# Swapping the writers of the second scan's inputs, and reordering the last sums, transposes and stores

**Trace summary.** The page is one execution under the profiler, slowest core; times in us unless marked ns, Lnnn a source line. Parts: engine busy times, 40 slices in busy tenths (PEclk is TensorE's granted clock), DMA queues, the critical chain, the costliest instruction groups (busy, mean ns, idle before and its releaser), DMA issues.

```text
span 109.1 us, 4019 instructions; the slowest of 8 cores (108.4 to 109.1 us)
## 1 busy us (share of the span) xinstructions
PE 100.6 (92%) x1629; PEld 81.2 (74%) x1629; DVE 71.6 (66%) x183; ACT 62.5 (57%) x129; POOL 43.7 (40%) x60
## 2 busy tenths in 40 slices
PE   6999999999999979999999999999988999799860
PEld 6788776778788867867977878485967789469750
DVE  0454934836779669666665749787646778789950
ACT  5053389487762736878477668837363474972230
POOL 8941095903031456320303067530423045283810
PEclk9999999999999999999999999999999999999996
DMA  2742202423420033000440144221300000000045
GB/s 71 167 111 65 90 0 66 142 53 84 131 66 9 15 97 109 2 6 0 116 126 12 22 107 124 53 62 52 91 8 0 9 3 0 0 3 0 6 128 160
DMA packets 11042, 6.45 MB, mean 59 GB/s; under 512 B 2372, under 2 KB 10791, under 8 KB 11024
## 3 DMA queue, kind: packets, MB, share of 16 engines
q1 hardware_dynamic: 10064, 5.71, 19.2%
q10 hardware_dynamic: 960, 0.49, 1.8%
HBM read 1.36 MB, written 0.79 MB: 20 GB/s over the span
## 4 chain that ended last, share of the span: by engine, by line
PE 64%; DMA 10%; ACT 8%; SPq 5%; DVE 5%; issue 4%; POOL 1%; POOLq 0%; ACTq 0%; DVEq 0%
PE v_ps L528 8%; PE op_ps L552 7%; PE qt_ps L515 7%; DMA v_sb<-v_tok 6%; PE score_ps L505 5%; PE scan_ps L656 5%; PE job_ps L598 5%; SPq L470 5%; PE pt_ps L539 4%; DMA by_token<-in_x 4%; PE op_ps L576 4%; ACT state L889 3%; PE score_ps L656 3%; PE scan_ps L598 2%; PE qt_ps L562 2%
## 5 line engine op out<-in xcount | busy, mean ns | idle before, releaser
L1252 POOL TENSOR_TENSOR probs<-probs,mx 128x480 f32<-128x480 f32 (+1 forms) x17 | 16.0, 944 | 46.9 <-DVE mx L1023 46.9
L1010 DVE TENSOR_TENSOR probs<-score_ps,fixed_in 128x480 f32<-128x480 f32 (+1 forms) x17 | 10.6, 622 | 8.0 <-PE score_ps L505 8.0
L844 ACT ACTIVATE v_tok<-v_ps 120x512 f32<-120x512 f32 (+1 forms) x12 | 7.2, 597 | 9.7 <-PE v_ps L528 8.1
L528 PE MATMUL v_ps<-weights,xw 99*120 99x256 f32 (+1 forms) x48 | 12.6, 385 | 0.0
L835 ACT ACTIVATE q_sb<-qt_ps 128x256 f32<-128x256 f32 x16 | 6.1, 383 | 10.0 <-PE qt_ps L515 9.9
L515 PE MATMUL qt_ps<-xp,weights 99*128 99x128 f32 x64 | 11.0, 294 | 0.0
L1023 DVE TENSOR_REDUCE mx<-probs 128x8 f32<-128x480 f32 (+1 forms) x17 | 10.6, 622 | 0.5
L830 ACT ACTIVATE probs<-probs 128x480 f32<-128x480 f32 (+1 forms) x17 | 9.8, 576 | 1.8 <-POOL probs L1252 1.8
L505 PE MATMUL score_ps<-k_bd,q_sb 64*32 64x120 f32 x512 | 10.4, 270 | 0.1
L552 PE MATMUL op_ps<-v_sb,pt_sb 128*32 128x66 f32 x480 | 10.1, 224 | 0.4 <-DVE x L1043 0.2
L552 PEld LDWEIGHTS op_ps<-v_sb,pt_sb 128*32 128x32 f32 x480 | 7.7, 108 | 3.6 <-issue 3.1
(11 more groups left out here) (151 smaller groups left out, 202.4 us busy)
## 6 DMA issues: line engine op xcount, KB each, us to landing
v_sb<-v_tok SPq DMA_DIRECT2D x24, 123.8 KB, 2.6
v_sb<-v_tok SPq DMA_DIRECT2D x8, 82.5 KB
out<-by_token SPq DMA_DIRECT2D x3, 192.0 KB, 2.6
by_token<-in_x SPq DMA_DIRECT2D x1, 384.0 KB, 3.1
v_sb<-v_tok SPq DMA_DIRECT2D x8, 41.2 KB
weights<-in_weights SPq DMA_DIRECT2D x1, 198.0 KB
by_token<-in_x ACTq DMA_DIRECT2D x1, 192.0 KB, 3.1
by_token<-in_x SPq DMA_DIRECT2D x1, 192.0 KB, 4.2
```

The source lines that it names most:

```text
L528: done = nc.tensor.matmul(dst, xw[:, g % 2, 2 * pair + t, 0:KC * (r1 - r0)], wv.rearrange("c (j e d) -> c e j d", e=2, d=depth), start=Tru ...
L1010: nc.vector.tensor_tensor(by_bank(probs[:, s % 2, heads_of(g), 0:NK], g), scores_of(g), by_bank(mask[:, heads_of(g)], g), ALU.add)\
L1252: nc.gpsimd.tensor_tensor(scores, scores, mx[:, s % 2, heads_of(g)].unsqueeze(2).broadcast_to(list(scores.shape)), ALU.subtract)\
```

**Timings so far.**

| what | us |
| --- | --- |
| median of 3 runs | 111.09 |
| the profiled execution's own time | 111.01 |
| its span, slowest core | 109.1 (cores 108.4 to 109.1) |
| granted TensorE clock, mean of the span | 0.99 to 1.00 |
| scale and bias of the second norm ready (L1087 ends) | 91.52 |
| last sum of the second scan ends (L1100) | 101.81 |
| GpSimd's part of `own` of the second image ends (L1299) | 102.96 |
| VectorE's two sums of the late diagonal parts (L1114) | 102.73 to 104.25 |
| last tile transposes (L680), then copy by ScalarE (L930) | 104.66 to 105.21, 105.25 to 105.74 |
| last copy of the first image, by VectorE (L1124) | 105.58 to 106.14 |

**Task.**

```python
def s6_scan(x, A, Bv, Cv, Dv, res_scale):
    # h_t = h_{t-1} @ A + Bv * x_t ; y_t = Cv*h_t + (Dv + res)*x_t
y_h = scan over H, for every column     # called columns in the kernel
y_v = scan over W, for every row        # called rows
diag_p, anti_p = scans of the two diagonals, added only on their own pixels
x = x + (y_h + y_v + diag_map + anti_map)     # scans of _gn(x)
```

**Patch.** For the second image ScalarE now writes the columns' part of the scan's inputs and VectorE the rows' part; the first image keeps the old division. In the tail GpSimd sums both halves of the first image one after the other, ahead of its sums for the second image. TensorE opens the tiles in PSUM after the second scan's first piece instead of after its last, then does the first image's transposes ahead of each half's products of the rows, and the transposes of `own` last. VectorE copies the first image's second half ahead of its tile copy, and the store of that half is issued ahead of the tiles'.

```diff
@@ sync
             store(0)
+            store(1)
             sp.wait_ge(tiles_copied[0], 1)
             sp.dma_start(*tiles_to_store(0)).then_inc(stored, 16)
-            store(1)
@@ tensor
             for p in range(len(PIECES[1])):
                 scan_product(1, p)
-            pe.wait_ge(averaged2, 1)
-            open_tiles(0)
-            pe.wait_ge(scan_add[0], len(PIECES[0]))
-            open_tiles(1)
+                if p == 0:
+                    pe.wait_ge(averaged2, 1)
+                    open_tiles(0)
+                    pe.wait_ge(scan_add[0], len(PIECES[0]))
+                    open_tiles(1)
+            out_transposes(0)
             out_rows(0)
+            out_transposes(1)
+            out_rows(1)
             out_own(0)
-            out_transposes(0)
-            out_rows(1)
             out_own(1)
-            out_transposes(1)
@@ scalar, scan_inputs
-                nc.scalar.activation(rows(i, t0, t1).rearrange("c w h -> c h w"), tokens[:, :, t0:t1], ACT.Identity, bias=b_bv[:, i, :], scale=s_bv[:, i, :])\
-                    .then_inc(in_act[i], 1)
+                if i == 0:
+                    dst, src = rows(i, t0, t1).rearrange("c w h -> c h w"), tokens[:, :, t0:t1]
+                else:
+                    dst, src = columns(i, t0, t1), tokens[:, t0:t1]
+                nc.scalar.activation(dst, src, ACT.Identity, bias=b_bv[:, i, :], scale=s_bv[:, i, :]).then_inc(in_act[i], 1)
@@ vector, scan_inputs
-                nc.vector.tensor_scalar(columns(i, t0, t1), tokens[:, t0:t1], mean2[:, i, :], s_bv[:, i, :], ALU.subtract, ALU.mult)\
-                    .then_inc(in_dve[i], 1)
+                if i == 0:
+                    dst, src = columns(i, t0, t1), tokens[:, t0:t1]
+                else:
+                    dst, src = rows(i, t0, t1).rearrange("c w h -> c h w"), tokens[:, :, t0:t1]
+                nc.vector.tensor_scalar(dst, src, mean2[:, i, :], s_bv[:, i, :], ALU.subtract, ALU.mult).then_inc(in_dve[i], 1)
@@ vector, tail
+            out_copy(1)
             tiles_copy()
-            out_copy(1)
@@ gpsimd, tail
             finish(0)
+            finish(1)
             add_down(1, 0)
             add_down(1, 1)
             pool.wait_ge(down_pool[1], 2)
             pool.wait_ge(line_terms[1], 1)
             add_lines(1, weighed_lines[:, 1], *LINE_CHUNKS[0])
-            finish(1)
```

**Estimate beforehand.** The second scan's start and what follows its last sum were taken to set the end. Savings of 0.65 us and 0.7 or 0.8, together 1.4 to 1.5, take 111.05 to about 109.6 us, within 108.8 to 110.5.

**Effect.** Run time went down by 0.78%.

The kernel after the change takes 110.35 us (median of 5 runs, 110.13 to 110.53) against 111.09 before; the ratio is 0.9922, 95% interval 0.9902 to 0.9942, that is 0.6 to 1.1 us less. The profiled execution took 110.28 us, its slowest core's span is 108.5 us.

What follows compares the result with a forecast made beforehand.

Steps and rivals of the forecast that it cites:

- the exchange of the writers: Start of second scan: with ScalarE writing columns and VectorE rows, the third sum starts near 94.2 instead of 94.84, 0.65 us less.
- TensorE's program order at the end: Tail after the scan's last sum: the new order needs 3.6 us instead of 4.3, another 0.7 or 0.8 us off.
- the old order held the first image's second half behind GpSimd's late sum: Old tail: this half waited for GpSimd's late sum, VectorE's copy ending at 106.14, 4.3 us after the last sum.
- VectorE's two late sums of the diagonals: Tail: VectorE's late diagonal sums end in time, at 103.6 at the latest.
- VectorE writes transposed rows as fast as columns: Second scan's inputs: if this holds, all inputs are there by 93.5 us.
- the way to the slower side: Second scan's start: VectorE pays 1.3 ns an element, scan 0.6 us late, store contention eats the tail's gain; 111.5 us.
- ScalarE's term: Second scan's inputs: ScalarE writes its three groups of columns in about 1.5 us, by 93.1.
- the gain is carried to the scan's last sum: Second scan: product and sum alternate without slack, so 0.65 us carries to the last sum, 101.8 becoming about 101.15.
- I leave its latency unchanged: Last store: a tile store issued near 104.7 instead of 106.16, taking as long after its issue as before.

**Why the prediction was right in direction and too large in size.**

The forecast was 109.6 us, 1.4 to 1.5 us less, within 108.8 to 110.5. Measured were 110.35 against 111.09 us, ratio 0.9922, so the way and the range held, and the gain is little more than half of what was added up. By stages it is 0.72 us at the end, 0.37 us from the exchange of the writers, and 0.22 us given back behind the last issue.

**Main cause of the gain: TensorE's program order at the end.** From the scan's last sum to the issue of the last store the kernel needed 4.35 us before and 3.63 after, 0.72 less; the forecast was 0.7 to 0.8. With only the tail changed the stage is 3.63 too, and with only the writers changed it stays 4.35. The pieces: with the first image's first transposes put back behind the first batch of the rows' products the stage is 3.96, so doing them while TensorE waits for the last sum gives 0.33. The other 0.39 have no run for each part; the traces give 0.33 for the wait for GpSimd's sum of the diagonals, which is gone as the tiles come last (the first tiles began 1.16 us after the products of the rows, where 0.83 is enough), and 0.07 for a last copy of 0.49 us on ScalarE in place of 0.56 on VectorE.

**A step of the reasoning that was wrong without harm:** the prediction said that the old order held the first image's second half behind GpSimd's late sum. It did not. That sum ended at 104.20, the transposes that read it began at 105.05, and with GpSimd's sum alone moved ahead in the old kernel the stage stayed at 4.35 us. TensorE's own queue held that half. The early sum is only what lets the transposes stand before the tiles. It also took VectorE's two late sums of the diagonals out of the way: the forecast had them end by 103.6, and they ended at 102.78.

**The exchange of the writers: right mechanism, term over-sized.** Forecast was 0.65 us off the scan, on the assumption that VectorE writes transposed rows as fast as columns. Measured were 0.37 us: from the scale to the third sum 3.60 us became 3.23, in the kernel with both parts and in the one with the writers alone. The assumption failed. VectorE's write of 384 elements took 480 ns as columns and 646 as rows, 256 elements 410 and 521: 0.43 ns an element more. With VectorE's rows written untransposed (wrong inputs for the rows' scans) the third sum came at 3.01 us. That is 0.22 of the missing 0.28 us. The other 0.06 are mostly the forecast's rounding: it had all inputs in at 93.5, where VectorE's columns had ended at 93.55, 2.32 us after the scale's start; the untransposed rows ended 2.32 us after it too, and the third sum started 0.69 us later. The exchange still pays, because ScalarE pays more than twice as much for the transposition: its 384 elements fell from 1,054 ns to 696, 0.93 ns an element. So the way to the slower side, in which VectorE pays as much as ScalarE and the scan starts 0.6 us late, did not come. ScalarE's term was sized too small as well: its three writes of columns were put at 1.5 us, after its reads of states, and took 1.81. That cost nothing, since ScalarE was through at 93.35 and VectorE at 93.79.

**That the gain is carried to the scan's last sum held:** third to last sum took 6.97 us before and 6.98 after.

**"I leave its latency unchanged": wrong, and the other large part of the miss.** From the last store's issue to the end took 3.01 us before and 3.23 after, 0.22 given back. It goes with the new tail: the kernels with the old tail show 3.01, 2.96 and 3.00 us, those with the new one 3.23, 3.23, 3.18 and 3.26. The new order puts the second image's two stores last and 0.27 us apart. They write pieces of 384 bytes, where the first image's write 1,536. With the second image written in 1,536-byte pieces (pixels in wrong places), and the same 0.27 us between the issues, the stage fell to 2.60 us and the device time to 109.59, so short pieces cost the new order 0.63 us. The old order stored the second image in short pieces too, but one of these stores 1.29 us ahead of the last issue and a store of long pieces last. The records of the packets show where the 0.22 us are (means of the cores). With the old tail the last data packet ended 1.99 to 2.10 us after the last issue and the store landed 0.52 to 0.59 us after that; with the new tail it is 2.14 to 2.15 and 0.65 to 0.73, and with 1,536-byte pieces throughout 1.74 and 0.47. So more than half of what was given back is a later landing behind the last data, where a store of short pieces is the last one. That the order of the stores causes it is argued, since no run changed it alone, and how much the nearness of the two adds was not tried.

The Trainium skill, DMA: Bandwidth & Descriptors, section Specifications, names 512 bytes as the least transfer that runs at line rate. The runs here agree: pieces of 384 bytes levelled off near 325 GB/s, pieces of 1,536 went at 340 to 440.

The sum by stages: 0.37 + 0.72 - 0.22 = 0.87 us, which agrees with the ratio's 0.78% of 111.09. The mean spans differ by 0.77, since in the profiled execution after the change the cores happened to reach the second norm's scale 0.09 us later, on which the change has no hold. The medians of the device times differ by 0.74, inside the interval of 0.6 to 1.1.

**What to carry to other kernels.**

When the stores of a tail are reordered, price the stores themselves: bytes a piece, and how long the last one takes to land after its issue (here 2.62 us before and 2.84 after). A saving up to the last issue is not yet a saving at the end. When a transposed write is moved to another engine, it need not be free there (here 0.43 ns an element); look for what that engine's own next work waits for. And where an engine waits for the last of a chain of sums, put finished work of another image into that gap, ahead of what the chain releases, and not behind it.

**What the runs showed of the hardware that was not expected.**

VectorE ends its work for the second image with two small sums of 16 elements each, with both tensor inputs in SBUF. In the kernel before they took 271 and 1,325 ns (shortest, mean and longest in ns):

```profile
L1114 DVE SCALAR_TENSOR_TENSOR own<-state,vecs,own x2: 271/798/1325, 102.7 to 102.9; 96x16 f32<-96x16 f32 x2
```

GpSimd's sum of 512 elements (1.28 us) started at 102.92, with the second of them. With that sum moved earlier and nothing else changed the two took 273 and 233 ns. The Trainium skill, SBUF — State Buffer, section Who interferes with whom, says that a VectorE instruction with two SBUF inputs contends with a GpSimd instruction that reads SBUF, and calls the ports that they share an exclusive lock. This fits: before the change the second sum ended at 104.25, right after GpSimd's at 104.20, so it was held up to the end of the other rather than slowed. It cost no time here: with GpSimd's sum moved, the time from the last sum of the scan to the last issue stayed at 4.35 us.

The transposed write, which reads runs of 8 or 12 elements and writes one element every 264 bytes (66 sequences of 4 bytes), cost 0.43 ns an element more than the plain one on VectorE and 0.93 on ScalarE (groups of 384 elements).

A store landed later behind its last data packet where its pieces were short: 0.65 to 0.73 us with 384-byte pieces last, 0.47 to 0.59 with 1,536-byte pieces last (means of eight cores in eight executions).
